# A Mamba-style stage in groups of 512 tokens with its rows spread within SBUF, and routers that stream tokens in strips of 32

## The edit

The recurrent stage convolves and activates in groups of 512 tokens, interleaved with the projections, where it used batches of 1024. The rows of decay, B and C go from RT straight to the 64 partitions of a batch by one DMA with a repeated source; only the x rows still pass through DRAM. The sigmoid is taken after the spread, on 128 partitions. The gate rows z and the summed outputs of the four groups lie in four strips of 32 partitions, so that one instruction on 128 partitions takes the silu and one the gating product. The routers hold the weights (padded to 32 columns) as the stationary operand and stream 512 tokens at a time, one group per strip; VectorE copies the strips out of PSUM, four transposes turn them, and the bias addition reads the turned result. Four one-element square roots (and one sigmoid) are placed on ScalarE at the end of earlier phases. The host pads and tiles w_in, b_z, w_out, ssum and wr to match.

```diff
-        wr = [sb(f"wr{l}", [P, DC, E], F32) for l, E in enumerate((E0, E1))]
+        wr = [sb(f"wr{l}", [P, DC, VW], F32) for l in range(2)]
...
         order = sb("order", [P, E0], F32)
-        w_in = sb("w_in", [P, DC, DI + NS], F32)
+        w_in = sb("w_in", [P, DC, DI + VW], F32)
         w_x = sb("w_x", [P, IC, 72], F32)
         b_x = sb("b_x", [72, 1], F32)
-        b_z = sb("b_z", [NS, 1], F32)
-        w_out = sb("w_out", [NS, D], F32)
-        ssum = sb("ssum", [P, 2, NS], F32)
+        b_z = sb("b_z", [P, 1], F32)
+        w_out = sb("w_out", [P, D], F32)
+        ssum = sb("ssum", [P, 2, VW], F32)
+        spent = sb("spent", [P, 5], F32)
         ARENA = 37700
         arena = sb("arena", [P, ARENA], F32)
         cur = [0]
...
+        LT = at([P, G], F32)
...
-        ZT = at([NS, T], F32)
-        ZS = at([NS, T], F32)
-        YG = at([NS, T], F32)
+        ZT = at([P, G], F32)
+        ZS = at([P, G], F32)
+        YG = at([P, G], F32)
...
+        def fetch_root(act, n):
+            act.activation(spent[:, n:n + 1], epsc[:, 0:1], ACT.Sqrt)
+
         def wo_act(act, l):
             for j in range(4, NG * DC):
                 copy_cx(act, l, j)
+            if l == 0:
+                fetch_root(act, 2)
 
         def wo_dve(v, l):
             v.wait_ge(sem("bo_added"), 1)
...
 
         def router_pe(pe, l, n):
             E = (E0, E1)[l]
-            for b in range(NB):
-                pe.wait_ge(sem("ln_done"), DC * (b // 4 + 1))
-                for k in range(DC):
-                    last = pe.matmul(PS[:, 0, b * E:(b + 1) * E], XN[:, k, b * P:(b + 1) * P], wr[l][:, k, :], start=k == 0, stop=k == 1)
+            pe.wait_ge(sem("ln_done"), NG * DC)
+            for k in range(DC):
+                for g in range(NG):
+                    last = pe.matmul(PS[VW * g:VW * (g + 1), 0, :], wr[l][:, k, :], XN[:, k, g * G:(g + 1) * G], start=k == 0, stop=k == 1)
             last.then_inc(sem("logits"), 1)
+            for q in range(4):
+                if q % 2 == 0:
+                    pe.wait_ge(sem("logits_evac"), q // 2 + 1)
+                last = pe.transpose(PS[:, 3, q * P:(q + 1) * P], LT[:, q * P:(q + 1) * P], ident[:, :])
+            last.then_inc(sem("logits_turned"), 1)
             pe.wait_ge(sem("shifted"), 1)
             pe.matmul(PS[:, 1, 0:P], upper[:, :], SELF[:, :], start=True, stop=True)
             pe.matmul(PS[:, 2, 0:P], ones[:, :], SELF[:, :], start=True, stop=True).then_inc(sem("counted"), 1)
@@ -817,9 +829,13 @@
                 c(v.tensor_tensor(out_sel, rank, wide(t3[:, :]), ALU.is_equal))
 
             v.wait_ge(sem("logits"), 1)
+            for q in range(2):
+                v.tensor_copy(LT[:, 2 * q * P:2 * (q + 1) * P], PS[:, 0, 2 * q * P:2 * (q + 1) * P]).then_inc(sem("logits_evac"), 1)
+            v.wait_ge(sem("logits_turned"), 1)
             o = ROW["bs"] if l == 0 else ROW["gb"]
-            c(v.tensor_tensor(lg, PS[:, 0, 0:NB * E].rearrange("p (b e) -> p b e", e=E),
-                              rows[:, o:o + E].unsqueeze(1).broadcast_to([P, NB, E]), ALU.add))
+            c(v.tensor_tensor(lg.rearrange("p (g q) e -> p g q e", q=4),
+                              PS[:, 3, :].rearrange("p (q g e) -> p g q e", q=4, e=VW)[:, :, :, 0:E],
+                              rows[:, o:o + E].unsqueeze(1).unsqueeze(1).broadcast_to([P, NG, 4, E]), ALU.add))
             largest(t1[:, :], sel[:, 0])
             if l == 0:
                 c(v.tensor_tensor(l2, lg, wide(t1[:, :]), ALU.subtract))
...
             tile_steps(act, l, body)
+            if l == 0:
+                fetch_root(act, 3)
 
         def moe_dve(v, l):
             def body(i, x):
...
         def mlp_dve(v):
...
                 .then_inc(sem(name), 1)
 
 
-        SCAN = dram("scan_rows", [4, B, NS, S], F32)
+        XROW = dram("x_rows", [B, NS, S], F32)
+
+        def strip(g):
+            return slice(VW * g, VW * (g + 1))
 
         def mamba_pe(pe):
             n = 0
             for g in range(NG):
                 for c in range(IC + 1):
-                    M = P if c < IC else NS
+                    M, at_ = (P, slice(0, P)) if c < IC else (VW, strip(g))
                     pe.wait_ge(sem("ln_done"), max(2 * g + 2, min(n, 3) + 1))
                     if n >= 4:
                         pe.wait_ge(sem("xz_evac"), n - 3)
-                    pe.matmul(PS[0:M, n % 4, :], w_in[:, c % 2, c * P:c * P + M], XN[:, c % 2, g * G:(g + 1) * G], start=True, stop=False)
+                    pe.matmul(PS[at_, n % 4, :], w_in[:, c % 2, c * P:c * P + M], XN[:, c % 2, g * G:(g + 1) * G], start=True, stop=False)
                     n += 1
                     if c % 2:
                         for e in (c - 1, c):
-                            M = P if e < IC else NS
-                            pe.matmul(PS[0:M, (n - 1 - c + e) % 4, :], rest(w_in[:, 1 - e % 2, e * P:e * P + M], e % 2),
+                            M, at_ = (P, slice(0, P)) if e < IC else (VW, strip(g))
+                            pe.matmul(PS[at_, (n - 1 - c + e) % 4, :], rest(w_in[:, 1 - e % 2, e * P:e * P + M], e % 2),
                                       rest(XN[:, 1 - e % 2, g * G:(g + 1) * G], e % 2), start=False, stop=True).then_inc(sem("xz_projected"), 1)
             for g in range(NG):
-                pe.wait_ge(sem("silu_done"), 3 * B if g >= 2 else 3)
+                pe.wait_ge(sem("silu_done"), IC * (g + 1))
                 for k in range(IC):
                     last = pe.matmul(PS[0:72, 4 + g, :], w_x[:, k, :], XS[:, k, g * G:(g + 1) * G], start=k == 0, stop=k == IC - 1)
                 last.then_inc(sem("dbc_projected"), 1)
             pe.wait_ge(sem("weighted_states"), 1)
             for g in range(NG):
-                pe.matmul(PS[0:NS, g, :], ssum[:, g // 2, :], UU[:, g % 2 * G:(g % 2 + 1) * G], start=True, stop=True)\
-                  .then_inc(sem("ys_summed"), 1)
+                last = pe.matmul(PS[strip(g), 0, :], ssum[:, g // 2, :], UU[:, g % 2 * G:(g % 2 + 1) * G], start=True, stop=True)
+            last.then_inc(sem("ys_summed"), 1)
+            pe.wait_ge(sem("ys_gated"), 1)
             for b in range(NB):
-                pe.wait_ge(sem("ys_gated"), b // 4 + 1)
                 if b >= 4:
                     pe.wait_ge(sem("mamba_added"), b - 3)
-                pe.matmul(PS[:, 4 + b % 4, 0:D], YG[:, b * P:(b + 1) * P], w_out[:, :], start=True, stop=True)\
+                pe.matmul(PS[:, 4 + b % 4, 0:D], YG[strip(b // 4), b % 4 * P:(b % 4 + 1) * P], w_out[strip(b // 4), :], start=True, stop=True)\
                   .then_inc(sem("mamba_projected"), 1)
 
         def mamba_act(act):
-            n = 0
+            def silu(g):
+                for c in range(IC):
+                    act.wait_ge(sem("conv_done"), IC * g + c + 1)
+                    act.activation(XS[:, c, g * G:(g + 1) * G], XV[:, c, g * G:(g + 1) * G], ACT.Silu).then_inc(sem("silu_done"), 1)
+
             act.wait_ge(sem("pads_zeroed"), 1)
             for g in range(NG):
                 b, o = g // 2, g % 2 * G
                 for c in range(IC + 1):
+                    n = 4 * g + c
                     act.wait_ge(sem("xz_projected"), n + 1)
                     if c < IC:
-                        ins = act.activation(XC[:, c, b, 3 + o:3 + o + G], PS[:, n % 4, :], ACT.Identity,
-                                             bias=c128[:, C128["b_in"] + c:C128["b_in"] + c + 1])
+                        act.activation(XC[:, c, b, 3 + o:3 + o + G], PS[:, n % 4, :], ACT.Identity,
+                                       bias=c128[:, C128["b_in"] + c:C128["b_in"] + c + 1]).then_inc(sem("xz_evac"), 1)
                     else:
-                        ins = act.activation(ZT[:, g * G:(g + 1) * G], PS[0:NS, n % 4, :], ACT.Identity, bias=b_z[:, 0:1])
-                    ins.then_inc(sem("xz_evac"), 1)
-                    n += 1
-                if g % 2:
-                    act.wait_ge(sem("xz_evac"), n)
-                    for c in range(IC):
-                        act.activation(XV[:, c, b * S:(b + 1) * S], XC[:, c, b, 0:S], ACT.Identity, scale=conv_w(0, c),
-                                       bias=c128[:, C128["conv_b"] + c:C128["conv_b"] + c + 1]).then_inc(sem("first_tap"), 1)
+                        act.activation(ZT[strip(g), :], PS[strip(g), n % 4, :], ACT.Identity, bias=b_z[strip(g), 0:1]).then_inc(sem("xz_evac"), 1)
+                act.wait_ge(sem("xz_evac"), 4 * (g + 1))
+                for c in range(IC):
+                    act.activation(XV[:, c, g * G:(g + 1) * G], XC[:, c, b, o:o + G], ACT.Identity, scale=conv_w(0, c),
+                                   bias=c128[:, C128["conv_b"] + c:C128["conv_b"] + c + 1]).then_inc(sem("first_tap"), 1)
+                if g:
+                    silu(g - 1)
+            silu(NG - 1)
+            act.activation(ZS[:, :], ZT[:, :], ACT.Silu).then_inc(sem("z_silu"), 1)
+            act.activation(spent[:, 0:1], epsc[:, 0:1], ACT.Sigmoid)
```

(86 more changed lines are left out.)

## The program it belongs to

```python
# routers: logits = xt @ Ws + bs (192 x 8), and xm @ gate_w.T + gate_b (192 x 4)
# recurrent stage (x is [2, 1024, 192], D_INNER = 384, N = 8)
xz = x @ W_in + b_in
xc, z = jnp.split(xz, 2, axis=-1)
xt = depthwise_causal_conv4(xc) + conv_b
xc = jax.nn.silu(xt)
delta = jax.nn.softplus(xc @ W_dt + b_dt)[..., :N]
BC = (xc @ W_x + b_x)[..., D_STATE:]
Bm, Cm = BC[..., :N], BC[..., N:]
decay = jnp.exp(-delta)          # = sigmoid(-(xc @ W_dt + b_dt))
xn = xc[..., :N]
# over time: h[i,j] = h[i,j] * decay[j] + Bm[j] * xn[i];  y[i] = sum_j Cm[j] * h[i,j]
out = pad(ys) * jax.nn.silu(z) @ W_out + b_out   # only the first 8 channels count
```

## Baseline

| what | us |
|---|---|
| median of the timed runs | 1365.4 |
| profiled execution, its own time | 1364.35 |
| its span in the trace | 1362.5 |
| TensorE busy | 1156.6 (85%) |
| VectorE busy | 715.8 (53%) |
| ScalarE busy | 686.8 (50%) |
| first router: first logit matmul to VectorE's first use of the logits | 398.78 to 410.80 |
| recurrent stage: first projection matmul to last addition to H and its statistics | 599.78 to 684.3 |
| of it, scan instruction | 665.13, 2.29 long |
| second router: first logit matmul to VectorE's first use | 1125.67 to 1137.53 |
| mean granted TensorE clock, share of full speed | 0.921 |

### Its profile

The page is one execution under the profiler, slowest core; times in us unless marked ns, Lnnn a source line. Parts: engine busy times, 40 slices in busy tenths (PEclk is TensorE's granted clock), DMA queues, the critical chain, the costliest instruction groups (busy, mean ns, idle before and its releaser), DMA issues. The chain is left out here.

```text
span 1362.5 us, 23025 instructions
## 1 busy us (share of the span) xinstructions
PE 1156.6 (85%) x7632; PEld 671.9 (49%) x7632; DVE 715.8 (53%) x1251; ACT 686.8 (50%) x1335; POOL 268.8 (20%) x460
## 2 busy tenths in 40 slices
PE   3789999999983999757448999999998985699992
PEld 2453333333382888621225333333336665488882
DVE  2688888888443000046467888888851135100003
ACT  2457777777830333236035777777784221333330
POOL 4223110011002344210012311111101000444431
PEclk9989999999975999978669999999999995799997
DMA  7032222222013466410213222222201011466665
GB/s 104 2 46 36 37 36 32 32 32 35 2 47 96 150 189 196 124 31 9 61 46 47 28 34 36 35 35 35 35 2 36 1 47 47 140 195 192 194 186 167
DMA packets 63253, 96.63 MB, mean 71 GB/s; under 512 B 21132, under 2 KB 41236, under 8 KB 62932
## 3 DMA queue, kind: packets, MB, share of 16 engines
q1 hardware_dynamic: 55972, 81.32, 26.4%
q0 software_dynamic: 7040, 13.90, 3.7%
q10 hardware_dynamic: 176, 0.59, 0.1%
HBM read 63.36 MB, written 13.24 MB: 56 GB/s over the span
## 5 line engine op out<-in xcount | busy, mean ns | idle before, releaser
L687 DVE TENSOR_REDUCE arena<-PS 128x1 f32<-128x1024 f32 x384 | 453.2, 1214 | 63.6 <-PE PS L533 63.4
L626 ACT ACTIVATE arena<-PS 128x512 f32<-128x512 f32 x768 | 420.5, 602 | 125.6 <-PE PS L546 117.5
L546 PE MATMUL PS<-arena 99*128 99x512 bf16 x768 | 261.2, 382 | 6.5 <-ACT arena L626 3.6
L533 PE MATMUL PS<-arena 96*128 96x512 bf16 x768 | 230.9, 382 | 10.4 <-DVE arena L447 8.0
L558 PE MATMUL PS<-arena 128*32 128x256 f32 x3072 | 206.2, 385 | 0.0
L1070 DVE TENSOR_TENSOR arena<-PS,arena 128x384 f32<-128x384 f32 x34 | 18.9, 557 | 303.0 <-PE PS L1011 303.0
L546 PEld LDWEIGHTS PS<-arena 99*128 99x128 bf16 x768 | 72.2, 96 | 169.2 <-ACT arena L626 93.2
L1011 PE MATMUL PS<-arena 128*128 128x192 f32 x816 | 141.7, 330 | 1.6 <-DVE arena L1070 1.6
L1011 PEld LDWEIGHTS PS<-arena 128*128 128x128 f32 x816 | 131.7, 190 | 12.8 <-issue 12.8
L558 PEld LDWEIGHTS PS<-arena 128*32 128x32 f32 x3072 | 80.4, 109 | 111.9 <-ACT arena L626 56.5
L1049 ACT ACTIVATE arena<-PS,arena 128x256 f32<-128x256 f32 x204 | 78.0, 481 | 85.1 <-PE PS L1001 85.1
(11 more groups left out here) (168 smaller groups left out, 1077.5 us busy)
## 6 DMA issues: line engine op xcount, KB each, us to landing
arena<-in_moe_w SPq DMA_DIRECT2D x68, 576.0 KB, 4.4
arena<-arena SPq DMA_DIRECT2D x96, 96.0 KB, 2.7
arena<-arena SPq DMA_DIRECT2D x96, 64.0 KB, 2.7
arena<-yrows SPq DMA_DIRECT2D x12, 384.0 KB, 5.6
arena<-in_moe_b SPq DMA_DIRECT2D x34, 96.0 KB
arena<-arena SPq DMA_DIRECT2D x96, 32.0 KB, 2.3
arena<-arena SPq DMA_DIRECT2D x192, 1.5 KB
xrows<-arena SPq DMA_DIRECT2D x2, 1536.0 KB, 6.6
```

Source lines behind the costliest of these rows:

```text
L533: last = pe.matmul(PS[:, SQ_BANK[x % 2] + half, :], KQ[1][s][0:KA, qb * P:(qb + 1) * P], KQ[0][s][0:KA, half * 512:(half + 1) * 512], star ...
L546: pe.matmul(PS[:, bank, :], KQ[0][s][:, kb * P:(kb + 1) * P], KQ[1][s][:, half * 512:(half + 1) * 512], start=True, stop=True).then_inc(se ...
L626: act.activation(PR[:, x % 8, half * 512:(half + 1) * 512], PS[:, sk_slot(x, half)[0], :], ACT.Exp, scale=HD ** -0.5).then_inc(sem("k_take ...
L687: v.tensor_reduce(MX[:, s, qb:qb + 1], PS[:, SQ_BANK[x % 2]:SQ_BANK[x % 2] + 2, :].rearrange("p a b -> p (a b)"), AX, ALU.max)\
```

## Forecast, written ahead of the run

The prediction took the kernel as a chain of phases with nothing else running beside the changed places, so the end gains what they lose: routers 13, root tables 5, recurrent stage 16, sum 34 us, thus 1331 us, range 1321 to 1344.

## On the chip

Change in run time: -1.3%.

The kernel takes 1346.82 us (median of four runs, 1343.06 to 1348.75) against 1363.8 us before, a ratio of 0.9874 with a 95% interval of 0.9852 to 0.9896. (The prediction started from 1365.4, the median of three of the four runs before.) It is faster by 1.3%, 17 us, half of the 34 us forecast, and 2.8 us above the upper end of the range. The profiled execution took 1347.27 us with a span of 1345.7 us.

The account below looks back on a forecast made before the run.

Parts of the forecast that it names:

- From the last 72-row result to the scan: Recurrent stage: without the DRAM store, but with the sigmoid behind the load, 11 to 12 us in place of 14.6.
- The routers, with the weights stationary and four groups of tokens in four strips: Both routers: 16 overlapping logit records replace 64, gaining some 6.5 us per router, 13 in all.
- The forecast's own terms: Per router: logit wait 11.98 or 11.82 us; new matmuls 2.2, copy, transposes and handovers 2, later start 0.8.
- Four loads of the root table, moved into idle time of ScalarE: Norms: a 1.28 us table load stands before the square root; moving four such loads gains 5 us.
- The convolution in groups of 512 tokens in place of 1024: Recurrent stage: last convolution has half the work, so the last 72-row result comes 10 to 11 us earlier.
- The rival that I named: Direct spreads: repeated SBUF reads are slow, scan starts 50 us after the last result, about 1369 us; slower kernel given 0.02.
- The gate and the summed outputs in four strips of 32 partitions: Recurrent stage, scan's start to output projection: the strips take 3 us off 9.7 us.

## Looking back

### Why the prediction was right in its direction and twice too large

The main cause is one step. Decay, B and C rows lie in eight neighbouring partitions each, and the new DMAs that repeat them straight from there to 64 partitions moved about 50 GB/s, where the loads of the same rows from DRAM in the old kernel moved 87 to 218 GB/s on two queues, about 155 on average, and 112 to 151 GB/s when the new kernel was made to load them so, on one queue. From the last 72-row result to the scan it took 28.2 us, against 14.6 us before. With the same rows placed four partitions apart, and the same queue, order and repetition, it took 16.8 us and the kernel 1334.96 us in place of 1346.82. The forecast had put this stretch at 11 to 12 us; the 16 to 17 us that it took more are about the whole difference between the 34 us forecast and the 17 measured.

The Trainium skill (SBUF — State Buffer, "Door 1: The DMA port swizzle") has an account of the rate: DMA reaches SBUF through 16 ports, picked by bits 2 to 4 and bit 6 of the partition number, at 27.2 GB/s each. By its table partitions 0 to 7 and 32 to 39 share two ports, 54 GB/s as an estimate from that page, and a step of two partitions reaches four, 109 GB/s. The traces agree for eight neighbours, with about 50 GB/s, and for the first batch's decay and B rows at a step of two, with 95 to 103. In the second batch a step of two ran at 116 to 129 GB/s, above that estimate; x rows from DRAM, and C rows from partitions 64 to 78, were among those, and the runs don't separate them. For a step of four, with eight ports, the page would give 218 GB/s as an estimate; the trace shows 108 to 138, so there another limit holds. The runs show that the place of the source rows sets the rate; that it does so through the ports rests on that page and on the two rates that fit it.

The limit that is left stays open, with one lead: the packets took about half of the time of the 16 DMA engines both with the rows side by side (46.9% at 52 GB/s) and with the rows four apart (52.1% at 126 GB/s). A packet took about 0.52 us and 0.24 us by these figures, as an estimate. The DMAs that repeat the rows have 8 entries in their outermost dimension, and no run cut them otherwise.

Point by point:

- *The routers, with the weights stationary and four groups of tokens in four strips, were to gain 6.5 us each.* Right in mechanism, a little small. Norm and logits together became 8.8 and 9.0 us shorter, of which 1.3 us each is the table load; 7.5 and 7.7 us are the router's. The forecast's own terms (12.0 less 2.2, 2 and 0.8) give 7.0, not 6.5. The logit matmuls took 1.92 us where I put 2.2. The projection to 72 rows has no strips and the same full clock:

```profile
614.71 7.95 PE L1207 MATMUL PS<-arena,w_x 128*72 128x512 f32 x18
```

  Its 18 records of 512 columns took 0.44 us each; 16 such would take 7.1 us, an estimate, so the strips made them about 3.7 times as fast. The Trainium skill (TensorEngine Tiling (Array Packing), "Theoretical Speedup") allows up to four times for 32 columns, and the 3.7 agree with it.
- *Four loads of the root table, moved into idle time of ScalarE, were to gain 5 us.* Three were worth 1.3 us each: VectorE's wait for the root fell from 1.72 to 0.43 us. The fourth was worth nothing. It stood in the normalisation of the stored H that follows the recurrent stage, and there VectorE waits for a store of H that lands later. First before, then after:

```profile
689.93 0.38 DVE L1335 TENSOR_SCALAR H<-H,arena 128x192 f32<-128x192 f32 x1 [1.96 <-DMA h_kept<-H]
```

```profile
678.74 0.67 DVE L1341 TENSOR_SCALAR H<-H,arena 128x192 f32<-128x192 f32 x2 [3.20 <-DMA h_kept<-H]
```

  The wait for the store grew from 1.96 to 3.20 us, and from the aggregation to this row it took 5.1 us both times. I had counted a load without looking at what ended next to it. 3.9 us, not 5.
- *The convolution in groups of 512 tokens in place of 1024 was to bring the last 72-row result 10 to 11 us nearer.* Right: from the first projection to the last 72-row result 50.8 us became 40.6.
- *From the last 72-row result to the scan, with the rows spread within SBUF, "11 to 12 us".* This is the step that failed: it took 28.2 us. I had asked only which copy was dropped and not how fast the new one could read. The rival that I named, repeated reads of the same few SBUF partitions, came near the mechanism: few partitions side by side it was, but not the repetition, which is the same with the rows four apart. I had priced it at 50 us and given a slower kernel 2 chances in 100; it was less than half as dear, and the kernel was still faster. A smaller share belongs to the order: the store of the second batch's x rows stood behind the first batch's spreads. With the x rows on another queue alone the scan came 3.8 us sooner, and no gain could be measured in the kernel's time. With the rows four partitions apart as well it came 11.6 us after the last result and the kernel took 1331.92 us, close to what the forecast had for both.
- *The gate and the summed outputs in four strips of 32 partitions were to take 3 us off the stretch from scan to output projection.* 2.0 us came in, 9.7 to 7.7. The rest was the same cause: the product after the scan waited 1.30 us for C rows. With rows four partitions apart the stretch from scan to output projection took 6.4 us, 3.3 less than before.
- *Not in the sum:* the second experts stage took 227.6 us against 225.0, and 226.3 to 227.7 in five variants of the new kernel. Its first matmul waits for the gathered token rows, and they came later: 34.0 us after the second router's first use of the logits, where it was 33.1 before. First before, then after:

```profile
1170.62 1.09 PE L989 MATMUL PS<-ident,arena 128*128 128x128 f32 x4 [12.03 <-DMA arena<-xrows,arena]
```

```profile
1152.10 1.08 PE L1005 MATMUL PS<-ident,arena 128*128 128x128 f32 x4 [12.95 <-DMA arena<-xrows,arena]
```

  The clock came back later too. This is the window from 32.4 to 42.4 us behind that first use, again before and then after (busy us of TensorE, its weight loads, VectorE, ScalarE, GpSimd, then the granted clock, the DMA share and GB/s):

```profile
1170.00:1180.00 10.00, 8.18 (x39) 6.50 (x40) 0.00 (x0) 5.19 (x11) 3.79 (x4) 0.72 0.23 70
```

```profile
1150.50:1160.50 10.00, 7.20 (x28) 5.69 (x30) 0.00 (x0) 3.39 (x6) 3.78 (x4) 0.59 0.25 75
```

  The granted clock is 0.72 before and 0.59 after, a mix of the full 2.4 GHz and half of it. In the 20 us before this window it was 0.50 in both kernels, and TensorE stood idle in the second half of them. How the 2.7 us divide between the later rows and the later clock is not shown, nor whether the 10 us less of logit matmuls (11.82 before, 1.92 now) had a part in either. The router that stands before this stage gained 7.7 us.
- *The unchanged start of the kernel* took 385.6 us against 388.8. In five variants of the new kernel with the same start it took 386.3 to 389.2, so the 3.2 us are the spread between executions and no effect of the change.

Added up: norms and routers gave 19.3 us where 18 were forecast, the convolution 10.2, the strips 2.0 and, by chance, the start 3.2, and the other stages took 4.3 back. That is 30.4 us, near the 31 forecast without the direct copies; without the luck of the start it is 27.2. The direct copies in place of the way through DRAM were forecast to give 3 us and cost 13.6, which leaves 16.8 us in the traces, beside the 17 us measured.

### What to carry to other kernels

A round trip through DRAM that is replaced by a direct SBUF to SBUF copy is not free of a source rate: ask in how many, and which, partitions the source rows lie, since rows in eight neighbouring partitions went at 50 GB/s and the same rows four apart at more than twice that. Where a matmul makes the rows, spacing its weight columns places them at next to no cost: from the first projection matmul to the last result it took 40.62 us side by side and 40.65 us four apart. Of several table loads or waits that are to vanish, check each for what else ends beside it.

### What the runs showed of the hardware that was not expected

- Spreads from eight neighbouring partitions ran at about 50 GB/s, from every second one at 95 to 103 in the first batch and 116 to 129 in the second, from every fourth at 108 to 138, where loads from DRAM on the same queue ran at 112 to 151. The share of the DMA engines' time in use was about half at 52 GB/s (46.9%) as at 126 GB/s (52.1%).
- A queue with slow DMAs in it slows its issuer as well: with the x rows on another queue, six crowded spreads took SyncE 19.35 us to issue, six spaced ones 5.71 us; and a 32 KB store issued behind crowded spreads landed 11.5 us after its issue began, where the first batch's landed in 1.8.
- In four neighbouring strips of 32 output columns, 16 float32 matmul records of 512 columns, 592 ns each, took 1.92 us together, at full clock.
